# Token sums of the normalised rows from ScalarE's accumulator output instead of TensorE products with ones

## The edit

`sums` keeps only the products of the exponentials with ones. The write of the float32 rows `h_f` now has an accumulator output: for each channel, the sum over the 512 tokens of what it writes, into a new tile `hsum`. That is the sum of `h` with its bias in it, so one VectorE operation behind the last batch of `keys` takes off `T * sa` for all batches and fills `v_in`. `value_sums` waits for it. The second layer norm uses the same helper without the accumulator output.

```diff
+        hsum = sb("hsum", [P, DC, B])
...
             def sums(u, par, to):
                 for p in range(PR):
                     for a in (HI, LO):
                         for j in range(TC):
-                            pe.matmul(bank[to][:, p:p + 1], kx[:, a, j, p * P:(p + 1) * P], ones[:, :], start=(a == HI and j == 0), stop=(a == LO and j == TC - 1))
-                for c in range(DC):
-                    for a in (HI, LO):
-                        for j in range(TC):
-                            op = pe.matmul(bank[to][:, PR + c:PR + c + 1], xhat2[par][:, a, j, c * P:(c + 1) * P], ones[:, :],
-                                           start=(a == HI and j == 0), stop=(a == LO and j == TC - 1))
+                            op = pe.matmul(bank[to][:, p:p + 1], kx[:, a, j, p * P:(p + 1) * P], ones[:, :], start=(a == HI and j == 0), stop=(a == LO and j == TC - 1))
                 op.then_inc(s_sum, 1)
...
             def value_sums():
 
                 pe.wait_ge(s_sume, B)
+                pe.wait_ge(s_vin, 1)
...
-            def h_copy(n, c, dst, src, first=False):
+            def h_copy(n, c, dst, src, first=False, sums=True):
...
                 act.activation(dst[HI][c], src[:, :], ACT.Identity, bias=mod_cur[:, c:c + 1], scale=mod_cur[:, 2 + c:3 + c]).then_inc(s_hh, 1)
-                act.activation(h_f[:, c, :], src[:, :], ACT.Identity, bias=mod_cur[:, c:c + 1], scale=mod_cur[:, 2 + c:3 + c]).then_inc(s_hh, 1)
+                act.activation(h_f[:, c, :], src[:, :], ACT.Identity, bias=mod_cur[:, c:c + 1], scale=mod_cur[:, 2 + c:3 + c],
+                               accum_out=hsum[:, c, bass.ds(n, 1)] if sums else None).then_inc(s_hh, 1)
...
-                h_copy(B + b, c, h2, bank[H2_BANKS[c]])
+                h_copy(B + b, c, h2, bank[H2_BANKS[c]], sums=False)
...
             def sums_copy(u, to):
                 dve.wait_ge(s_sum, u + 1)
-                dve.wait_ge(s_ca, u + 1)
-                dve.tensor_copy(k_raw[:, u, :], bank[to][:, 0:PR])
-                at = v_in[:, :, 0, bass.ds(u, 1)]
-                dve.tensor_tensor(at, bank[to][:, PR:PR + DC].unsqueeze(2), ca_cur[:, :].unsqueeze(2), ALU.mult).then_inc(s_sume, 1)
+                dve.tensor_copy(k_raw[:, u, :], bank[to][:, 0:PR]).then_inc(s_sume, 1)
...
             keys(LAST, 1, True, False)
+            dve.wait_ge(s_hh, 4 * B)
+            dve.scalar_tensor_tensor(out=v_in[:, :, 0, :], in0=modT[:, :, 0:2].rearrange("p b c -> p c b"), scalar=-float(T), in1=hsum[:, :, :],
+                                     op0=ALU.mult, op1=ALU.add).then_inc(s_vin, 1)
```

More of the change, by code:

```diff
@@ L275, in build @@
         s_gm = sem("gmax_ready")
+        s_vin = sem("value_sums_in_ready")
         s_sc = sem("scale_ready")
```

## The computation

```python
h = _layernorm(x, axis=-1) * (1 + ca) + sa

def softmax_kernel(data, P, is_query):
    ...
    return ratio * (jnp.exp(dd - diag - mx) + EPS)
q, k, v = (proj(Wq), proj(Wk), proj(Wv))
qp = softmax_kernel(q, P, is_query=True)
kp = softmax_kernel(k, P, is_query=False)
k_cumsum = kp.sum(axis=-2)
D_inv = 1.0 / jnp.einsum('bhnm,bhm->bhn', qp, k_cumsum)
ctx = jnp.einsum('bhnm,bhne->bhme', kp, v)
```

## The kernel as it stood

| | |
|---|---|
| median of 3 runs | 893.54 us (892.43 to 893.88) |
| the profiled execution, its own time | 892.87 us |
| span of its records | 891.0 us |
| busy in the span, TensorE products | 819.4 us (92%) |
| busy, VectorE | 644.9 us (72%) |
| busy, ScalarE | 476.0 us (53%) |
| busy, GpSimd | 484.5 us (54%) |
| mean granted TensorE clock | 0.963 of full speed |

### One profiled run, no edit

One profiled execution on the slowest core, in us unless ns is written; L12 is line 12 of the kernel. 1 busy time (PEld: TensorE's weight loads), 2 busy tenths in 40 slices (PEclk: granted clock), 3 DMA queues, 4 the chain that ended last, 5 costly groups with the idle time before them and its releaser, 6 DMA issues.

```text
span 891.0 us, 17589 instructions
## 1 busy us (share of the span) xinstructions
PE 819.4 (92%) x6217; PEld 521.6 (59%) x6217; DVE 644.9 (72%) x1357; ACT 476.0 (53%) x794; POOL 484.5 (54%) x393
## 2 busy tenths in 40 slices
PE   4699999999999997968499999999999999999797
PEld 3244545646465554735356758658567586585564
DVE  4856456363655764575889898998998989989544
ACT  3455636365463526343187484583774855837532
POOL 3544325243342505245478688586786885867723
PEclk9889999999999998886899999999999999999999
DMA  8500000000000000113114142350330422503310
GB/s 308 171 24 25 1 25 1 24 24 0 24 0 24 0 1 1 25 24 77 40 39 93 33 115 40 70 114 12 77 94 26 108 49 70 113 12 77 72 30 24
DMA packets 83149, 46.41 MB, mean 52 GB/s; under 512 B 71874, under 2 KB 76554, under 8 KB 83106
## 3 DMA queue, kind: packets, MB, share of 16 engines
q1 hardware_dynamic: 83106, 45.84, 20.2%
HBM read 24.79 MB, written 4.25 MB: 33 GB/s over the span
## 4 chain that ended last, share of the span: by engine, by line
PE 34%; issue 23%; POOL 20%; DVE 16%; ACT 3%; DMA 1%; POOLq 0%; DVEq 0%; SPq 0%; ACTq 0%
PE bank L670 8%; PE bank L686 6%; POOL kexp L483 6%; POOL w L483 4%; POOL work L545 3%; DVE xhat L1533 3%; POOL xhat L483 3%; PE bank L838 2%; POOL rstd L487 2%; PE bank L936 2%; PE bank L662 1%; POOL wkp_s L483 1%; PE bank L708 1%; PE bank L918 1%; PE bank L903 1%
## 5 line engine op out<-in xcount | busy, mean ns | idle before, releaser
L483 POOL TENSOR_TENSOR kexp<-scores,kexp 128x1024 f16<-128x1024 f32 x32 | 70.0, 2187 | 116.6 <-ACT kexp L1213 116.6
L483 POOL TENSOR_TENSOR wkp_s<-sq_f,wkp_s 128x512 f16<-128x512 f32 x64 | 82.6, 1291 | 82.3 <-DVE wkp_s L1715 82.3
L1557 DVE TENSOR_REDUCE kdg<-sq_f 128x8 f32<-128x512 f32 x64 | 43.8, 684 | 90.8 <-ACT sq_f L1203 90.8
L838 PE MATMUL bank<-hT,wq_s 128*128 (+1 forms) x384 | 100.8, 403 | 0.1
L670 PE MATMUL bank<-wk_s,hT 128*128 128x512 f16 x384 | 96.3, 388 | 3.8 <-issue 3.8
L670 PE MATMUL bank<-wkp_s,hT 128*128 128x512 f16 x384 | 95.4, 386 | 0.0
L686 PE MATMUL bank<-kexp,xhat 128*128 128x512 f16 x384 | 89.0, 379 | 1.6 <-POOL kexp L483 1.0
L918 PE MATMUL bank<-xhat,wi_s 128*128 128x512 f16 x336 | 81.7, 379 | 1.6 <-DVE hT L2010 1.6
L545 POOL TENSOR_TENSOR work<-work,qrec 128x512 f32<-128x512 f32 x64 | 69.9, 1092 | 18.9 <-DVE qrec L1754 18.9
L483 POOL TENSOR_TENSOR w<-work,w 128x512 f16<-128x512 f32 x64 | 73.6, 1155 | 9.4 <-ACT w L1283 9.4
L936 PE MATMUL bank<-wo_s,kexp 128*128 128x256 f16 x672 | 77.6, 273 | 0.0
(11 more groups left out here) (192 smaller groups left out, 1756.2 us busy)
## 6 DMA issues: line engine op xcount, KB each, us to landing
x_in<-in_L_attn_x SPq DMA_DIRECT2D x16, 512.0 KB, 3.4
work<-k_scratch SPq DMA_DIRECT2D x7, 512.0 KB, 4.1
out_x<-xhat SPq DMA_DIRECT2D x7, 512.0 KB
scores<-w SPq DMA_TRANSPOSE x128, 2.5
row_a<-rows_scratch SPq DMA_DIRECT2D x8, 256.0 KB, 3.4
hT<-in_wk_t SPq DMA_DIRECT2D x1, 1024.0 KB, 6.0
featT<-in_L_attn_Wk SPq DMA_DIRECT2D x1, 1024.0 KB, 8.5
kexp<-in_L_attn_Wq SPq DMA_DIRECT2D x1, 1024.0 KB, 7.7
```

Source lines behind the costliest of these rows:

```text
L483: return pool.tensor_tensor(out, value, hi, ALU.subtract)
L838: op = pe.matmul(bank[PROJ_BANKS[p % 2]][:, :], wq_s[:, st, c, p * P:(p + 1) * P], hT[:, b, mv, c, :], start=(a == 0 and c == 0), stop=(a ...
L1557: dve.tensor_reduce(kdg[s % 2][:, :], heads(sq_f[s % 2][:, :]), AX.X, ALU.add).then_inc(s_kdg, 1)
```

## Measured

The edit saved 0.53% of the run time.

The changed kernel takes 888.92 us (median of 12 executions, 886.18 to 890.75) against 893.74 us before (889.60 to 894.66). The ratio is 0.9947, with a 95% interval of 0.9934 to 0.9961, so it is faster by 0.53%, some 4.7 us. The forecast was 890.8 us with a range of 889.7 to 892.9: the direction was right and the size too small.

A forecast was written before the change was run, and what follows sets the result against it. The prediction took TensorE as the bound, busy for 233.65 of 235 us between 90 and 325 us. Its terms, -2.9 - 0.3 + 0.5 = -2.7 us, led from 893.54 to 890.8 us, range 889.7 to 892.9.

The forecast's parts named there:

- TensorE bounds the key stage, and sixteen products are worth 0.41 us a batch.: Key stage, 90 to 325 us: TensorE is full, so removing sixteen one-column products saves 7 x 0.41 = 2.9 us.
- The eighth batch counts 0.3 us.: Last batch, at 362.5 us: its removed products are on the chain, but later waits take some back; 0.3 us saved.
- Two accumulator outputs push the prologue by 0.4 us, and 0.1 us in batch 1.: Prologue and batch 1: ScalarE's accumulator outputs delay the first key product about 0.4 us, and batch 1 perhaps 0.1.
- The output costs over a microsecond, and the kernel gets slower.: Rival: outputs over a microsecond hold up squares and second transpose, prologue and eight batches; 895.4 us, chance of slower 0.07.

## Afterwards

### Why the prediction was wrong in size

| TensorE, last batch | TensorE, the seven others | accumulator | median us | mean granted clock, median of the executions |
|---|---|---|---|---|
| 16 of one column | 16 of one column | no (before) | 893.7 | 0.963 |
| 16 of one column | 16 of one column | yes | 894.42 | 0.962 |
| 16 of one column | 16 of one column | yes, unused | 894.54 | 0.963 |
| 16 of one column | none | yes | 890.04 | 0.962 |
| none | 16 of one column | yes | 892.54 | 0.966 |
| none | none | yes (after) | 888.92 | 0.9665 |
| none | none | no | 888.21 | 0.966 |
| 32 of one column | 32 of one column | no | 902.22 | 0.960 |
| 2 of 504 columns | none | yes | 889.01 | 0.9665 |
| none | 2 of 504 columns | yes | 892.13 | 0.968 |

The main cause of the measured 4.7 us is that TensorE, which is busy for 233.65 of 235 us in the key stage, no longer does the products with ones. Put back with all the rest of the change kept, they raised the time from 888.92 to 894.42 us. With them put back in the last batch alone or in all but the last, the times part this: resampling the executions of the four kernels gives 3.9 us for the first seven batches (95% interval 2.7 to 4.8) and 1.7 us for the last (0.8 to 2.9). In the traces the sixteen take 0.40 us a batch, so the last batch holds more than their length.

- **"TensorE bounds the key stage, and sixteen products are worth 0.41 us a batch."** Right on the trace. From the first to the last product of the row of maxima it was 267.4 us before, 265.0 after and 267.4 with the products put back: 2.4 us for six batches. The products are cheap for what their records say, 0.16 us each, as they overlap: 0.41/16 = 26 ns from start to start. The Trainium skill has that floor in "TensorE: Matmul & The Clock Gate", section "Wait — 56ns, not 53.3ns?": about 25 ns between starts however few the columns. The trace agrees.
- **"The eighth batch counts 0.3 us."** This is the step that failed. It measured 1.7 us (0.8 to 2.9): 1.1 us by the medians with the other batches' products out, 1.9 us with them in. The prediction took only the length of the products and let later waits take some of it back; the granted clock is not in its sum. In the kernel before, the clock fell to half (0.66 on average from 362 to 367 us) right behind the 64 + 16 one-column products and the small ones that follow, and six query products took 2.72 us and not 1.46. From the sums to the context products the trace has 9.23 us before and 7.33 us after, 1.9 us less. The row with 2.72 us stood in the trace of before, and the sum took no account of it.
- **What the fall hangs on** is only in part shown. With two products of 504 columns in place of the sixteen, equally long and begun within 0.04 us of the same point of the trace, the clock stayed up (1.46 us for the six query products); with the sixteen it fell (2.68 us). That pair speaks for the kind of work, against a gap and against a shift of 0.4 us. In all four traces with sixteen in the last batch the query products took 2.68 to 2.72 us, in the five with none of them there 1.46 us. Against it stands the kernel with thirty-two in each batch: behind the thirty-two of its last batch the query products took 1.45 us. So one-column products alone don't bring the fall, and no run tells what else it takes. The times of the pair, 889.01 and 890.04 us, differ by 1.0 us with an interval of -0.3 to 2.4. The mean clock is 0.962 or 0.963 in the four kernels with sixteen there and 0.966 to 0.968 in the five without, but it doesn't mark this fall: the profiled execution of the changed kernel has 0.962 and no fall here. The Trainium skill, in "TensorE: Matmul & The Clock Gate", section "HAM oscillation — how this bites in real kernels", puts such falls down to gaps in which TensorE idles. Here its records show none (5.00 of 5.00 us busy at a clock of 0.66), and the measurement decides: what TensorE did before this fall was a row of small products without a gap.
- **"Two accumulator outputs push the prologue by 0.4 us, and 0.1 us in batch 1."** The mechanism was right, the size half of it or less: each read has a record of 0.20 us but delays the next instruction by 0.10 us, and from ScalarE's first write to the first key product it is 5.38 us against 5.20. In the key loop they are free, as forecast; TensorE waits there no longer than before.
- **"The output costs over a microsecond, and the kernel gets slower."** Nothing of it: with the outputs alone added to the kernel before, the ratio was 1.0013 (0.9992 to 1.0035), at most 3.1 us where this rival needed 5. (Its sum gives 895.3 and not 895.4 us.)

By the times alone, the products cost 5.5 us when put back, and that kernel is 0.7 us above the kernel before (within the noise), which leaves 4.8 us between the medians. By the traces the corrected sum is -2.9 - 1.9 + 0.2 = -4.6 us (seven batches at 0.41, the last batch, the accumulator), near the 4.7 us of the ratio. That closeness is in part luck, as the 1.9 us is one stretch of one pair of traces, and those two executions differ by only 3.0 us. In the changed kernel's a half-clock stretch around 340 us lasted longer: from the first product of the identity with `k_all` to the first feature product it took 343.93 - 336.92 = 7.01 us, against 345.26 - 339.54 = 5.72 us before. That took 1.3 us of the gain. It looks like chance and not the change: two kernels whose instructions are the same up to there (the products put back in all batches, and in all but the last) had 5.73 and 6.89 us, in one trace each.

Two things stay open. By the medians the products of the seven batches cost 3.6 us or 4.4 us (last batch without or with), and not 2.9; the interval of 2.7 to 4.8 holds 2.9, so this may be scatter. Products of 504 columns there cost 3.2 us. No run separates the rest from the clock later in the kernel. And a gain of clock at one place need not reach the end: with 504-column products in the last batch the context products took 1.6 us less than in the changed kernel, yet the median is 889.01 against 888.92 us.

### What to carry to other kernels

Where TensorE is full, its small products are worth their start-to-start spacing on the chain, not their record. The clock can fall behind a row of one-column products (here 1.3 us on six query products), so read the granted clock and the length of the next dense products before a small term is sized. Sums over the free dimension can ride on a ScalarE write for 0.1 us of ScalarE's time each (128x512 here), which costs nothing where ScalarE has room. When medians and one pair of traces disagree by more than the noise, compare the half-clock stretches of both first.

### What the runs showed of the hardware that was not expected

With thirty-two one-column products in each batch behind the sixty-four, the clock fell in the middle of a gapless TensorE stretch in three of the first seven batches, and 32 products of 128 columns in float32 took 5.45 us rather than 3.82. With sixteen it did not fall at that place in any trace, but it did in the last batch, where twelve products of 128 columns and eight of two columns follow the one-column products; there, in turn, it did not fall at once with thirty-two. So the cost is not proportional: sixteen more for each batch cost 8.5 us, while the sixteen that the change removes cost 5.5 us when they are put back.
